# Four slots and an earlier issue for the value-projection weights of a fused attention and mixture-of-experts layer

**Profile.** How to read it: one execution, slowest core, us unless ns; L and a number is a source line. 1 busy time by engine, 2 the same in 40 slices (tenths; PEclk the granted TensorE clock), 3 DMA queues, 4 the chain that set the end, 5 groups by cost and what they waited for, 6 DMA issues and landing times.

```text
span 4012.5 us, 41585 instructions; the slowest of 8 cores (3997.9 to 4012.5 us)
## 1 busy us (share of the span) xinstructions
PE 3744.6 (93%) x16857; PEld 1682.0 (42%) x17200; DVE 356.4 (9%) x626; ACT 621.8 (15%) x589; POOL 668.0 (17%) x1073
## 2 busy tenths in 40 slices
PE   3788999999999999999999999999999999999994
PEld 1333444444444444444444344444444444444442
DVE  4421100000010000001010100100000010100001
ACT  0430030211102020211203012020201112030200
POOL 1111111111111111111111111112111111111110
PEclk9998999999999999999999999999999999999997
DMA  5653554545544544454547245455445544454444
GB/s 92 111 65 39 73 83 65 76 71 76 76 71 76 77 71 71 77 76 71 75 80 155 42 77 76 72 74 76 74 70 76 75 72 76 72 81 66 76 71 107
DMA packets 255706, 307.08 MB, mean 77 GB/s; under 512 B 51687, under 2 KB 182759, under 8 KB 255520
## 3 DMA queue, kind: packets, MB, share of 16 engines
q0 software_dynamic: 248608, 279.23, 47.7%
q1 hardware_dynamic: 6912, 25.17, 1.8%
HBM read 574.89 MB, written 8.39 MB: 145 GB/s over the span
## 4 chain that ended last, share of the span: by engine, by line
PE 85%; DVE 6%; another core or an unknown queue 4%; issue 2%; DMA 2%; ACT 1%; DVEq 0%; SPq 0%; ACTq 0%; POOLq 0%
PE P L450 41%; PE P L370 40%; DVE scr L464 3%; PE P L188 1%; PE P L400 1%; DMA x_rot<-x 1%; ACT vg L381 1%; DMA wvw<-wvf 1%; PE P L258 0%; DVE scr L229 0%; DVE scr L226 0%; DVE x_rot L494 0%; DMA scr<-x 0%; DVEq L46 0%
## 5 line engine op out<-in xcount | busy, mean ns | idle before, releaser
L450 PE MATMUL P<-wvw,vg 128*128 128x512 bf16 x8027 | 1806.8, 383 | 78.3 <-DVE scr L464 52.5
L370 PE MATMUL P<-xnF,wvw 128*128 128x512 bf16 x8024 | 1763.4, 379 | 22.9 <-ACT optF L197 7.8
L450 PEld LDWEIGHTS P<-wvw,vg 128*128 128x128 bf16 x8192 | 802.4, 98 | 1080.4 <-issue 149.8
L370 PEld LDWEIGHTS P<-xnF,wvw 128*128 128x128 bf16 x8192 | 798.6, 98 | 983.7 <-issue 22.9
L381 ACT ACTIVATE vg<-P,b1c_sb 128x1024 bf16<-128x1024 f32 x512 | 570.0, 1113 | 3014.6 <-PE P L370 3013.8
L427 POOL DMA_DIRECT2D wvw<-w2r x512 | 360.1, 706 | 1598.3 <-PE P L450 1524.0
L353 POOL DMA_DIRECT2D wvw<-w1r x512 | 272.2, 534 | 1495.0 <-PE P L370 1491.6
L464 DVE SCALAR_TENSOR_TENSOR scr<-P,wmap_sb,scr 128x512 f32<-128x512 f32 x256 | 192.0, 750 | 3254.0 <-PE P L450 3068.9
L188 PE MATMUL P<-xnF,wvw 128*128 128x512 bf16 x252 | 77.7, 464 | 31.2 <-DMA wvw<-wvf 16.6
L258 PE MATMUL P<-scr 128*128 128x128 f32 x128 | 25.5, 366 | 72.7 <-DVE scr L249 72.7
L400 PE MATMUL P<-wo_sb,optF 128*128 128x512 bf16 x250 | 59.8, 391 | 0.6 <-issue 0.3
(11 more groups left out here) (51 smaller groups left out, 136.2 us busy)
## 6 DMA issues: line engine op xcount, KB each, us to landing
wvw<-w1r POOLq DMA_DIRECT2D x512, 256.0 KB, 4.0
wvw<-w2r POOLq DMA_DIRECT2D x512, 256.0 KB, 4.2
x_rot<-x SPq DMA_DIRECT2D x28, 512.0 KB, 4.6
wvw<-wvf POOLq DMA_DIRECT2D x32, 256.0 KB, 5.3
out<-x_rot SPq DMA_DIRECT2D x16, 512.0 KB, 3.5
scr<-x SPq DMA_DIRECT2D x4, 512.0 KB, 7.3
wo_sb<-wo POOLq DMA_DIRECT2D x8, 256.0 KB, 13.6
b1c_sb<-b1c POOLq DMA_DIRECT2D x1, 128.0 KB, 14.9
```

The source lines that it names most:

```text
L370: pair=pair: t.matmul(pair[:, j * 512:(j + 1) * 512], w1sl[:, sl * 1024 + fc * 128: sl * 1024 + fc * 128 + 128], xnF[:, fc * T + half * 10 ...
L450: t.matmul(W2B[tl], vg[:, f1c * 1024 + tl * 128: f1c * 1024 + (tl + 1) * 128], w2sl[:, sl * 1024 + (f1c % 2) * 512: sl * 1024 + (f1c % 2) ...
```

**Timings so far.**

| what | value |
|---|---|
| time, median of 3 (lowest, highest) | 4014.4 us (4007.3, 4318.3) |
| profiled execution: its own time | 4014.1 us |
| profiled execution: span of its slowest core | 4012.5 us |
| spans of the 8 cores | 3997.9 to 4012.5 us |
| TensorE matmul busy | 3744.6 us, 93% |
| value-projection matmuls (line 188), busy | 77.7 us, 464 ns each |
| idle of TensorE in front of them | 31.2 us, of which 16.6 for the load of wvf and 13.8 for ScalarE's gelu |
| hidden-layer matmuls (line 370), busy | 1763.4 us, 379 ns each |
| GpSimd issue of one wvf load, of one w1 load | 892 ns, 534 ns |
| from 214 to 293 us (groups alternate with units) | TensorE busy 68.42 of 79 us, clock 1.00 |
| from 293 to 334 us (units alone) | TensorE busy 24.15 of 41 us, clock 0.74 |

**Computes.**

```python
xn = layernorm(x)
# attention: the softmax over m is not multiplied with anything that has m
att = softmax(einsum('blhd,bmhd->blmh', q, k) * scale, axis=2)
opt = einsum('blmh,blhd->blhd', att, v)       # rows of att sum to 1
attn = opt @ w_out.T + b_out
# mixture of experts: 8 experts, hidden width 4096, top 2
h1 = gelu(einsum('bth,efh->btef', xn, w1) + b1)
y  = einsum('btef,ehf->bteh', h1, w2) + b2
ffn = sum(take_top2(y) * softmax(top2_logits))
out = x + attn + ffn
```

**Modification.** The buffer of wvf grows from two slots of 1024 columns to four, and now takes the whole half of `wvw` that the `w2` loads use later. The load leaves the unit that needs it. The first four are issued together once token tile 4 has been emitted; after that, each unit issues the load for the unit four places later right behind its own matmuls, into the slot that it has just read. The first four `w2` loads each wait for the unit that read their slot last.

```diff
-    wvf_sl = wvw[:, 6144:8192]
+    wvf_sl = wvw[:, 4096:8192]
...
-    def emit_vp_unit(ts, vc):
-        idx = 8 * ts + vc
-        pair = SP[idx % 2]
-        sl = vc % 2
-        prev = (ts, vc - 2) if vc >= 2 else ((ts - 1, 6 + vc) if ts >= 1 else None)
+    load_ord = {}
+
+    def issue_vp_load(ts, vc):
+        sl = vc % 4
+        prev = (ts, vc - 4) if vc >= 4 else (
+            (ts - 1, vc + 4) if ts >= 1 else None)
         if prev is not None:
             p.wait("gpsimd", "pe", tok_vpmm[prev])
         nqv[sl] += 1
+        load_ord[(ts, vc)] = nqv[sl]
         p.do("gpsimd", lambda g, vc=vc, sl=sl: g.dma_start(
             wvf_sl[:, sl * 1024:(sl + 1) * 1024].rearrange(
                 "p (c n) -> p c n", c=NFC),
             d_wvf[vc].rearrange("c p n -> p c n")), inc=DQ[sl], inc_by=16)
+
+    def emit_vp_unit(ts, vc):
+        idx = 8 * ts + vc
+        pair = SP[idx % 2]
+        sl = vc % 4
+        if (ts, vc) not in load_ord:
+            issue_vp_load(ts, vc)
         wait_pair(idx % 2)
-        p.wait("tensor", DQ[sl], 16 * nqv[sl])
+        p.wait("tensor", DQ[sl], 16 * load_ord[(ts, vc)])
...
         tok_vpmm[(ts, vc)] = tok
+        if idx + 4 < 32:
+            issue_vp_load((idx + 4) // 8, (idx + 4) % 8)
         p.wait("scalar", "pe", tok)
...
-                elif DO_B and sl >= 2:
-                    p.wait("gpsimd", "pe", tok_vpmm[(3, 7)])
+                elif DO_B:
+                    p.wait("gpsimd", "pe", tok_vpmm[(3, 4 + sl)])
...
         if DO_B and tt % 4 == 3:
             ts = tt // 4
+            if ts == 0:
+                for vc in range(4):
+                    issue_vp_load(0, vc)
             vpq.extend([(lambda ts=ts, vc=vc: emit_vp_unit(ts, vc))
                         for vc in range(NFC)])
```

More of the change, by code:

```diff
@@ L123, in build_nc @@
     p = Plan(nc)
-    p.mksem("pe", "act", "dve", "dx0", "dx1", "dq0", "dq1", "dw1a", "dw1b",
+    p.mksem("pe", "act", "dve", "dx0", "dx1", "dq0", "dq1", "dq2", "dq3", "dw1a", "dw1b",
             "dw2a", "dw2b", "dw2c", "dw2d", "dw1c", "dw1d", "dcst", "dwv",
@@ L127, in build_nc @@
     DX = ("dx0", "dx1")
-    DQ = ("dq0", "dq1")
+    DQ = ("dq0", "dq1", "dq2", "dq3")
     DW1 = ("dw1a", "dw1b", "dw1c", "dw1d")
@@ L165, in set_pair @@
         pair_last[pidx] = (sem, tok)
-    nqv = {0: 0, 1: 0}
+    nqv = {0: 0, 1: 0, 2: 0, 3: 0}
     tok_vpmm = {}
-    def emit_vp_unit(ts, vc):
-        idx = 8 * ts + vc
-        pair = SP[idx % 2]
-        sl = vc % 2
-        prev = (ts, vc - 2) if vc >= 2 else ((ts - 1, 6 + vc) if ts >= 1 else None)
+    load_ord = {}
[3 more added lines that the diff above has]
+            (ts - 1, vc + 4) if ts >= 1 else None)
         if prev is not None:
```

**After the run.** The kernel now needs 2.7% more time.

The changed kernel is slower: the ratio to the kernel before is 1.0273, with a 95% interval from 1.0224 to 1.0323. It took 4109.9 to 4113.8 us, and the kernel before 4007.3 to 4014.4 us. (On this chip some executions of any kernel have the cores of a die at a lower clock; they are left out here, but for one of 4160.7 us that this ratio counts, and without which it is 1.025.) The forecast was 4060 us, at most 4085.

The account below looks back on a forecast made before the run. TensorE was taken as nearly full while projections alternate with hidden groups, and wvf loads as the bound in the last eight projections. 40 + 27 - 20 = 47 us, plus some 5 for the clock, from about 4011: 4060 us, range 4025 to 4085.

Parts of the forecast that it names:

- Main cause: In GpSimd's queue, w1 loads stand behind a wvf load that waits for the current unit's matmuls; before, they went out a group earlier.
- The gain: In the last eight projections, four slots and a lead of four let wvf loads overlap: about 20 us back of 39.
- the loss per group: Hidden groups: about 5 us for each of eight after the layernorm stage, 3 to 4 for each of eight inside it.
- Wait: From a projection's end to w1 landed: 0.6 us reaction, 0.9 wvf issue, 4.0 landing; about 5.5 to 6 us.
- Clock: In the new gaps before hidden groups the clock may fall: some 5 us in all.
- Slack in the layernorm stage: Eight groups inside it, transposes 9.2 us after the projection, 7 us group between: 3 to 4 us lost each, 27 together.
- The other side: w1 loads hide in slack, say behind waits for gelu that TensorE has anyway; the tail's 20 us prevail: 3992 us.
- The range: Whole kernel: 4025 to 4085 us around 4060; within 2% 0.88, slower by over 2% 0.10, faster by over 2% 0.02.

**Why the forecast direction was right and its size was not.**

**Main cause, forecast and confirmed.** GpSimd issues all weight loads in one order: those of the value projection (wvf) and those of the hidden layer (w1). The change put into it, behind each projection unit, a wvf load that waits for that same unit, and the w1 loads of the hidden group that TensorE runs next stand behind it. TensorE's wait for w1 went from nothing to 112.3 us, and the time from about 4012 to about 4112 us. With each wvf load issued for the unit three places later instead of four, so that it waits for the unit before the current one, the wait for w1 was 3.3 us and the kernel took 3991 to 3998 us, faster than the original. With only two slots, as originally, but each load waiting for the unit just emitted, it took 4128 to 4131 us. So the late wait makes the loss, and not the four slots, the bytes or the place in the queue.

**The gain, forecast and confirmed.** The forecast had 20 us back where the last eight units run alone, 39 us before. They took 16.1 us, so 23.4 us came back. Four slots with the load issued in the unit that needs it took 3990.5 to 3993.1 us, the gain without the loss.

**The step that failed: the loss per group.** The forecast took 5 us for each of the eight groups behind the layernorm stage and 3 to 4 us for each of the eight inside it, 67 us, and 5 us more for the clock over all of them: 72 us. Measured were 8.7 and 6.1 us per group with the clock in them, 118 us in all. Two terms were too small, and a third held:

- *Wait.* The forecast took 4.0 us for the landing of w1, the median over the whole kernel. In the stage where groups and units alternate it was 4.5 us already before the change, and with the change it was 5.6 to 5.7 us in the median, since a wvf load has just gone out ahead of it. In a kernel that leaves those wvf loads out it was 4.5 us, and the wait on core 7 fell from 112.1 to 82.3 us. A landing time must be taken from loads that have the same neighbours. The forecast also took off 1.0 us for a gap that TensorE had in front of a group before. Only every second group had it: 4.5 us for eight groups, 0.6 us each. With the change the eight groups behind the layernorm stage waited 54.7 us, so each lost 6.3 us by its wait and not 5.
- *Clock.* The forecast gave it 5 us. TensorE's granted clock fell from 0.98 to between 0.78 and 0.82, and a group of 32 matmuls took 9.49 us instead of 7.07: its first ones start 0.43 us apart, at 1.2 GHz, after the gap of 7 us. Over 16 groups this is 30 to 35 us: with idle TensorE time filled by unneeded matmuls, the same waits remained but the kernel took 4075.5 to 4076.7 us. The page "TensorE: Matmul & The Clock Gate" of the Trainium skill describes this in "HAM oscillation — how this bites in real kernels": a matmul loop that waits for a transfer in each step loses its fast clock in every wait, and begins each step slow. The trace agrees, with 9.49 us behind a gap and 7.07 us without one. The sign could have been read before the change: in the stretch where the units waited for wvf, eight matmuls took 3.57 us instead of 1.74, and the clock was 0.74.
- *Slack in the layernorm stage.* The forecast let slack hide a third of the delay there, without working it out, and this held: of some 70 us by which waits and matmuls grew inside that stage, about 21 us were hidden and 48.9 us reached the end. The 6.1 us per group are about two thirds of a larger delay, 8.7 us instead of 5.

**The other side was wrongly imagined.** The forecast named waits for gelu that might hide the w1 loads, for 3992 us. Idle time that gelu ended was 8.7 us after against 13.8 us before: 5 us in all. A time near 3992 us did come, but from removing the wait.

**The range.** It ended at 4085 us, 25 us above the forecast, while the terms for the groups and the clock were 46 us too small together (118 against 72). The new gap set off a second cost, the clock, in every one of the 16 groups; the upper end should have had both.

**What to carry to other kernels.**

When loads share one in-order queue, look at each load for the youngest event that it waits for, and then at what stands behind it: a prefetch that reuses the buffer just read holds back every load after it. Leave at least one buffer of distance, so that n buffers carry a lead of n - 1 (here four buffers and a lead of three) and the wait is over when the queue comes to it. Price an exposed load in the stage it is in, with its neighbours in flight, and add the slower matmuls that follow the gap.

The w1 loads cannot simply go to another engine's queue: the page "DMA: Bandwidth & Descriptors" of the Trainium skill ("SWDGE vs HWDGE vs iDMA") says that a transfer that changes the data type must be issued by GpSimd. In the traces here all float32 to bf16 weight loads are on GpSimd's queue; another placement was not run.

**Unexpected in the hardware's behaviour.**

- With a lead of three, w1 landed in 8.1 us in the median, longer than in the slow kernel (5.6 us), and TensorE hardly noticed: the loads went out 9.9 us ahead. The margin is under 2 us. Why the landing is that long was not isolated; other loads were in flight at the same time.
- 416 matmuls more made the changed kernel about 35 us faster, since they kept the clock up in gaps that were there anyway.
- In the last stage, eight units with four slots ran at a clock of 1.00 (16.1 us for eight units), where with two slots, and waits for wvf between them, the clock was 0.72 to 0.74. Fewer wvf loads were issued in that stage (5 against 7), since three of the four slots were already loaded when it began. Having the weights there paid twice, in the waits and in the clock.
